# Attention values as the stationary operand in four column tiles, row sums taken by ScalarE, and the self heads first in each slot

## The diff under test

The values become the stationary operand (128x32) and the transposed probabilities stream past them (128 columns). The four heads of a group write to the four strips of 32 output partitions, so the output is transposed already: `soT` and `coT` take the place of `so`, `co` and `oT`, and the units `self_oT` and `cross_oT` are gone. The ones behind the values are gone; ScalarE sums while it makes the self exponentials (`accum_out`) and makes a second, short exponential of the 32 top scores of each cross row for its sum. VectorE takes the reciprocals, TensorE broadcasts and transposes them in eight small matmuls a slot (`row_scales`), ScalarE copies these to SBUF, and VectorE multiplies. All four heads of a unit are multiplied in one place (`values`), so there are five `PT` buffers instead of two, and `qT` holds two tiles instead of four. Within a slot the four self heads come first, then the four cross heads; all self maxima are taken in the middle of the slot, and all four self exponentials are in its second half.

```diff
-    if cross_tile(s) is not None:
-        last = cross_tile(s) == NT - 1
-        u[0 if last else 4].append(("cross_oT", cross_tile(s)))
     t = cross_out_tile(s)
     if t is not None:
         u[1 if t == NT - 1 else 5 if t == cross_tile(s) else 0].append(("cross_out", t))
     if x1_tile(s) is not None:
         u[1].append(("feed", "x1", x1_tile(s)))
     if self_tile(s) is not None:
-        u[2].append(("self_oT", self_tile(s)))
         u[3].append(("self_out", self_tile(s)))
     if x2_tile(s) is not None:
         u[7 if x2_tile(s) == NT - 1 else 4].append(("x2T", x2_tile(s)))
@@ -205,7 +202,7 @@
 
 def items(s):
 
-    return [("self" if k % 2 == 0 else "cross", k // 2) for k in range(CELLS)]
+    return [("self", j) for j in range(HG)] + [("cross", j) for j in range(HG)]
 
 
 def scored(s, which):
...
-        rr = sb("rr", [P, 2, HG])
-        so = sb("so", [P, D])
+        sums, rr, scale_rows = sb("sums", [P, 2, 2, HG]), sb("rr", [P, 2, HG]), sb("scale_rows", [P, 2, P])
+        top_exp = sb("top_exp", [P, ROUNDS * 8])
+        soT, coT = sb("soT", [P, NG, P]), sb("coT", [P, NG, P])
 
         cq_stack, ck_stack = sb("cq_stack", [P, NG, HG, P], F32R), sb("ck_stack", [P, NG, HG, S], F32R)
-        cv = sb("cv", [P, NT, H, HD + 1])
+        cv = sb("cv", [P, NT, H, HD])
         score_rows = wa[:].rearrange("p c n -> p (c n)").rearrange("p (k n) -> p k n", n=S)
         cS = [[score_rows[:, HG * k + j, :] for j in range(HG)] for k in range(2)]
         cW = [score_rows[:, 2 * HG + j, :] for j in range(HG)]
         top8 = sb("top8", [P, HG, ROUNDS, 8])
         cnb = [sb(f"cnb{k}", [P, HG]) for k in range(2)]
-        co = sb("co", [P, D])
-
-        oT = sb("oT", [P, NC, P])
         xres, x1n, rown = sb("xres", [P, D]), sb("x1n", [P, D]), sb("rown", [P, D])
         x1stat, x1mv, x1col = sb("x1stat", [P, 6]), sb("x1mv", [P, 2]), sb("x1col", [P, 4])
...
                     C.plan(name, t)
@@ -661,8 +670,8 @@
 
                     def out_of(which, m):
 
-                        at = 0 if which == "self" else 256
-                        return out_ps[(m if which == "self" else m + LAG) % 2][:, at:at + HG * (HD + 1)]
+                        at = 0 if which == "self" else P
+                        return out_ps[(m if which == "self" else m + LAG) % 2][:, at:at + P]
 
                     def bank_free(s):
 
@@ -682,28 +691,41 @@
                             n, p = NT, cS[m % 2][j]
                         free("turned_read", turned_read, label)
                         for k in range(n):
-                            mm = pe.transpose(turned_ps[C.parity("turned_full", label)][:, k * P:(k + 1) * P],
+                            mm = pe.transpose(turned_ps[C.bank_of(label)][:, k * P:(k + 1) * P],
                                               p[:, k * P:(k + 1) * P], ident[:])
                         mm.then_inc(turned_full, step("turned_full", label))
 
-                    def values(s, which, j):
+                    def values(s, which):
+
                         m = turned(s, which)
-                        label = (which, m, j)
-                        pe.wait_ge(turned_read, upto("turned_read", label))
-                        if j == 0:
-                            bank_free(s)
-                        pt = PT[C.parity("turned_full", label)]
+                        pe.wait_ge(turned_read, upto("turned_read", (which, m, HG - 1)))
+                        bank_free(s)
                         n, v = (m // NG + 1, sv) if which == "self" else (NT, cv)
                         o = out_of(which, m)
                         g = place(m)[0]
                         for k in range(n):
-                            mm = pe.matmul(o[:, j * (HD + 1):(j + 1) * (HD + 1)], pt[:, k * P:(k + 1) * P],
-                                           v[:, k, HG * g + j, :], start=k == 0, stop=k == n - 1)
-                        if j == HG - 1:
-                            if which == "self":
-                                mm.then_inc(so_full, step("so_full", m))
-                            else:
-                                mm.then_inc(co_full, step("co_full", m))
+                            for j in range(HG):
+                                pt = PT[C.turned_into((which, m, j))]
+                                mm = pe.matmul(o[j * HD:(j + 1) * HD, :], v[:, k, HG * g + j, :], pt[:, k * P:(k + 1) * P],
+                                               start=k == 0, stop=k == n - 1)
+                        if which == "self":
+                            mm.then_inc(so_full, step("so_full", m))
+                        else:
+                            mm.then_inc(co_full, step("co_full", m))
+
+                    def row_scales(s):
+
+                        m, c = s - 2, s - LAG - 2
+                        if not on(m) and not on(c):
+                            return
+                        pe.wait_ge(recip, upto("recip", s))
+                        bank_free(s - 1)
+                        for k, n in ((0, m), (1, c)):
+                            if on(n):
+                                for j in range(HG):
+                                    mm = pe.matmul(out_ps[s % 2][j * HD:(j + 1) * HD, (2 + k) * P:(3 + k) * P],
+                                                   rr[:, k, j:j + 1].to_broadcast([P, HD]), ident[:], start=True, stop=True)
+                        mm.then_inc(r_full, step("r_full", s))
 
                     def scores(s, which, j):
                         n = scored(s, which)
...
                         elif kind in ("cross_out", "self_out"):
                             w, b = (woT, D) if kind == "cross_out" else (wproj, 0)
                             if u[1] == 0:
                                 pe.wait_ge(wo_in if kind == "cross_out" else wproj_in, 16)
                             pe.matmul(ps[:], ones16[64:67, :], bias16[64:67, b:b + D], start=True, stop=False)
-                            pe.wait_ge(shared_read, upto("shared_read", ((kind[:-3] + "oT", u[1]), 0)))
+                            if kind == "self_out":
+                                pe.wait_ge(so_norm, upto("so_norm", NG * u[1] + NG - 1))
+                            else:
+                                pe.wait_ge(co_norm, upto("co_norm", NG * u[1] + NG - 1))
                             for c in range(NC):
-                                mm = pe.matmul(ps[:], oT[:, c, :], w[:, c, :], start=False, stop=c == NC - 1)
+                                mm = pe.matmul(ps[:], (soT if kind == "self_out" else coT)[:, c, :], w[:, c, :], start=False,
...
@@ -837,22 +856,20 @@
                             mm = turn(ps, lambda c: feed[n % RING][:, c * P:(c + 1) * P])
                         mm.then_inc(shared_full, step("shared_full", u))
 
-                    last, started = None, None
+                    started = None
                     pe.wait_ge(consts, 9)
-                    pe.wait_ge(v_ones, 2)
                     for s in slots:
                         for n, ((which, j), cell) in enumerate(zip(items(s), cells(s))):
                             if turned(s, which) is not None:
                                 probs(s, which, j)
                             if scored(s, which) is not None:
                                 scores(s, which, j)
-
-                            active = turned(s, which) is not None or scored(s, which) is not None
-                            if last is not None and (active or last[:2] != (s, items(s)[(n + 1) % CELLS][0])):
-                                values(*last)
-                                last = None
-                            if turned(s, which) is not None:
-                                last = (s, which, j)
+                            if n == 0 and turned(s - 1, "cross") is not None:
+                                values(s - 1, "cross")
+                            if n == 1:
+                                row_scales(s)
+                            if n == HG and turned(s, "self") is not None:
+                                values(s, "self")
                             for u in cell:
                                 unit(u, s, u == started)
...
@@ -923,9 +940,14 @@
                     def copy_turned(s, which, j):
                         m = turned(s, which)
                         label = (which, m, j)
-                        k, n = C.parity("turned_full", label), (m // NG + 1) * P if which == "self" else S
+                        n = (m // NG + 1) * P if which == "self" else S
                         act.wait_ge(turned_full, upto("turned_full", label))
-                        act.activation(PT[k][:, 0:n], turned_ps[k][:, 0:n], ACT.Copy).then_inc(
+                        held = C.held_by(label)
+                        if held is not None and held[0] == "self":
+                            act.wait_ge(so_full, upto("so_full", held[1]))
+                        elif held is not None:
```

(127 more changed lines are left out.)

22 lines of the change are left out of this document (11 added, 11 removed).

## What the kernel has to compute

```python
x = x + attn(layernorm(x))             # causal self attention, 16 heads of 32
x = x + xattn(layernorm(x), ctx)       # cross attention, softmax over the top 32 scores of each row
x = x + ffn(layernorm(x))              # quantized gate, up and down, 2048 wide
# attn:  q, k normed per head; softmax(q k^T * scale + causal mask) v, then @ W_proj + b_proj
# xattn: scores = Q K^T * scale; w = softmax(top_k(scores, 32)); (w V[top]) @ Wo.T + bo
# ffn:   down(silu(gate(x)) * up(x)), weights rounded to -1, 0, 1 and rows to 255 levels
```

## Baseline

| | before |
|---|---|
| timed runs, us | 650.19, 632.66, 623.83 (median 632.66) |
| profiled execution, us | 621.69 |
| its span on the slowest core, us | 618.3 (the cores: 609.4 to 618.3) |
| TensorE (PE) busy, us | 531.3 (86%) |
| VectorE (DVE) busy, us | 453.4 (73%) |
| ScalarE (ACT) busy, us | 329.6 (53%) |
| GpSimd (POOL) busy, us | 229.8 (37%) |
| chain that ended last | PE 52%, DVE 24%, issue 8%, ACT 7%, POOL 5% |
| mean granted TensorE clock, by die | 0.773 and 0.794 |

### One profiled run, no edit

The page is one execution under the profiler, slowest core; times in us unless marked ns, Lnnn a source line. Parts: engine busy times, 40 slices in busy tenths (PEclk is TensorE's granted clock), DMA queues, the critical chain, the costliest instruction groups (busy, mean ns, idle before and its releaser), DMA issues.

```text
span 618.3 us, 7616 instructions; the slowest of 8 cores (609.4 to 618.3 us)
## 1 busy us (share of the span) xinstructions
PE 531.3 (86%) x2270; PEld 351.1 (57%) x2270; DVE 453.4 (73%) x1021; ACT 329.6 (53%) x629; POOL 229.8 (37%) x305
## 2 busy tenths in 40 slices
PE   0789999999989999999998999998479775588875
PEld 0235544465555777767666778766366554456423
DVE  5323654453899979796898396999979999997261
ACT  1035343254675767848493757756166754456241
POOL 2163013140054344443161513357163536438301
PEclk9999998799888585555796555778667878588796
DMA  7971668532330415222122210001021200010000
GB/s 218 335 264 44 184 196 245 147 105 55 101 119 18 154 36 164 75 86 89 66 69 85 77 45 0 1 2 34 1 53 34 51 2 17 0 36 19 17 34 17
DMA packets 23239, 50.86 MB, mean 82 GB/s; under 512 B 5024, under 2 KB 13216, under 8 KB 19360
## 3 DMA queue, kind: packets, MB, share of 16 engines
q1 hardware_dynamic: 23200, 50.39, 27.6%
HBM read 38.82 MB, written 3.15 MB: 68 GB/s over the span
## 4 chain that ended last, share of the span: by engine, by line
PE 52%; DVE 24%; issue 8%; ACT 7%; POOL 5%; SPq 1%; DMA 1%; DVEq 0%; POOLq 0%
PE bank L761 11%; DVE wa L1027 11%; PE bank L700 11%; DVE top L1022 9%; PE bank L719 8%; PE bank L685 6%; PE bank L798 4%; PE bank L825 3%; PE bank L733 3%; PE bank L816 2%; ACT mlp L991 2%; DMA bias<-bsplit 1%; PE bank L728 1%; PE bank L721 1%; POOL wa L1401 1%
## 5 line engine op out<-in xcount | busy, mean ns | idle before, releaser
L1027 DVE MATCH_REPLACE8 wa<-top,wa 128x512 f32<-128x512 f32 x256 | 171.1, 676 | 0.0
L1022 DVE MAX8 top<-wa 128x8 f32<-128x512 f32 x256 | 163.6, 680 | 0.0
L1401 POOL TENSOR_TENSOR wa<-wa 128x512 f32<-128x512 f32 x64 | 80.2, 1274 | 75.9 <-ACT wa L956 75.7
L928 ACT ACTIVATE PT<-bank 128x512 f32<-128x512 f32 (+3 forms) x128 | 66.1, 518 | 64.4 <-PE bank L685 64.1
L700 PE MATMUL bank<-cv,PT 128*128 128x33 f32 x512 | 87.1, 324 | 9.5 <-ACT PT L928 9.5
L700 PEld LDWEIGHTS bank<-cv,PT 128*128 128x128 f32 x512 | 87.0, 252 | 12.4 <-ACT PT L928 11.1
L719 PE MATMUL bank<-kT,qT 32*128 32x128 f32 (+3 forms) x128 | 65.6, 598 | 0.0
L700 PEld LDWEIGHTS bank<-sv,PT 128*128 128x128 f32 x320 | 60.5, 257 | 7.6 <-ACT PT L928 4.7
L700 PE MATMUL bank<-sv,PT 128*128 128x33 f32 x320 | 57.3, 320 | 3.3 <-ACT PT L928 3.3
L685 PE MATMUL bank<-ident,wa 128*128 128x128 f32 x256 | 52.8, 344 | 1.6 <-POOL wa L1401 1.6
L956 ACT ACTIVATE wa<-wa,cnb 128x512 f32<-128x512 f32 x64 | 43.0, 725 | 14.7 <-DVE wa L1027 14.6
(11 more groups left out here) (134 smaller groups left out, 771.7 us busy)
## 6 DMA issues: line engine op xcount, KB each, us to landing
stage<-in_mlp SPq DMA_DIRECT2D x24, 1024.0 KB, 6.9
ck_stack<-part SPq DMA_DIRECT2D x64, 64.0 KB, 2.0
wa<-in_wa SPq DMA_DIRECT2D x4, 768.0 KB, 9.6
cq_stack<-part SPq DMA_DIRECT2D x64, 48.0 KB, 2.0
late<-x_rows SPq DMA_DIRECT2D x8, 256.0 KB, 2.9
late<-in_x SPq DMA_DIRECT2D x4, 256.0 KB, 12.9
mlp<-in_ctx_t SPq DMA_DIRECT2D x1, 1024.0 KB, 10.0
mlp<-in_wck SPq DMA_DIRECT2D x1, 1024.0 KB, 12.0
```

Of the source, the lines that this page charges most:

```text
L928: act.activation(PT[k][:, 0:n], turned_ps[k][:, 0:n], ACT.Copy).then_inc(turned_read, step("turned_read", label))
L1022: dve.max(top8[:, j, r, :], src).then_inc(topk, step("topk", (c, r, "max", j)))
L1027: dve.match_replace(cW[j], top8[:, j, r, :], src, REPLACED).then_inc(topk, step("topk", (c, r, "replace", j)))
L1401: pool.tensor_tensor(cS[m % 2][j], cS[m % 2][j], cW[j], ALU.subtract).then_inc(cprob, step("cprob", (m, j)))
```

## Forecast, written ahead of the run

TensorE paced 180 to 420 us, with VectorE's 205 us as floor (at most 35 us to gain); VectorE paced 420 to 540. From about 624 us, less 20 there and about 1 at the end: 604 us, range 588 to 628.

## On the chip

New time over old: 1.012, so slower.

The changed kernel took 630.25 us (median of 10 runs, 625.57 to 638.57), the kernel before in the same comparison 623.68 us (median of 10, 618.35 to 650.19). The ratio is 1.012, with a 95% interval of 1.008 to 1.016: a little slower, by less than 2%.

A forecast was written before the change was run, and what follows sets the result against it.

The forecast's parts named there:

- The order of the heads: Within a slot, a self exponential needs VectorE's maxima by the fifth cell; a limit on the gain, given no separate price.
- The four strips overlap, and TensorE loses about 50 us between 180 and 420 us: Value matmuls on TensorE: 121 overlapping groups take 36 us, 54 less; scales give back 7, dropped transposes return some 4.
- The strongest way to the other side: Strips don't overlap, adding 25 to 35 us on TensorE: some 645 us; chance of slower by over 2% is 0.14.
- VectorE's waits shrink but don't go: From 180 to 420 us, waits for L700 (31.0 us) and score copies (26.1 us) shrink, gaining 20 us.
- ScalarE has room: ScalarE gains 64 small exponentials but is busy for only 162.75 of 240 us between 180 and 420 us.
- Nothing changes from 420 to 540 us: VectorE, with the top-32 search, is busy for 113.61 of 120 us and sets the pace; no gain counted there.

## Review

### Why the prediction was wrong

The main cause: TensorE's work did shrink, but VectorE sets the pace of the slots, and its wait at the start of each slot doubled, from 28.0 us for the finished outputs to 56.8 us (means over the cores), almost all of it for the row scales that ScalarE copies. Two variants of the changed kernel show that this wait is time. With VectorE's multiplication by the scales moved later in its program and nothing else changed, the wait for the scales fell from 53.5 to about 15 us, and the kernel took 609.8 to 613.4 us instead of 625.6 to 632.1 us; on the same four cores of one chip the median was 606.8 instead of 618.7 us. With the scales made half a slot earlier instead, the wait fell to 4.9 us and its one run with no core at a lower clock took 603.05 us, about what was forecast for the change; its cores with a granted clock of 0.786 or more had a median of 597.9 us, where no core of the changed kernel took less than 615.1. Each gain is more than the 6.6 us by which the change was slower. The order of the heads and the short exponentials have a part, below.

- *The four strips overlap, and TensorE loses about 50 us between 180 and 420 us.* The overlap and the total are right: 229.79 us of busy time became 177.61, 52 us less. The terms met it partly by luck. The values take 25.4 us there, where 36 were forecast (121 groups of four instructions, at 0.21 us each and not 0.3). The row scales take 7.4 us, where 7 were forecast, but as 32 groups at 0.23 us and not 24 at 0.3. Against the 11 us more that the values gave stand the other instructions of TensorE, which took 144.9 us, before 139.5, though the output transposes (4.6 us, forecast as 4) are gone. The Trainium skill says of strips, in "TensorE: Matmul & The Clock Gate", section "Measured speedup vs the span model", that three 32-column tiles run 2.38 times as fast as one after the other. The trace agrees that they overlap: with four strips of 128 streamed columns, 32 of the new instructions took 1.08 us, 0.135 us for four, where one 128-column transpose beside them took 0.15 us. No run has the same matmuls without overlap, so the factor itself wasn't measured.
- *The strongest way to the other side is that the four strips don't overlap, with some 645 us.* They overlapped, and the kernel was slower all the same, by another way. That VectorE's waits could grow wasn't weighed.
- *VectorE's waits shrink but don't go: 20 us gained.* This is the step that failed. The prediction named the path of the scales, VectorE to TensorE to ScalarE to VectorE, and gave it no price. The wait for the self scores shrank (26.8 to 21.2 us), that for GpSimd's differences too (14.1 to 0.9 us), but the wait at the normalisation rose by 28.8 us and 11.2 us came new for the short exponentials. All waits together rose by 12.9 us where they were to fall by 20. (The sum has a slip as well: 623.8 less 20 and less the 1 us at the end is 603 us, and not 604, which changes nothing.)
- *ScalarE has room, since it is busy for 162.75 of 240 us.* Wrong as a reason. Its share of busy time says nothing of when its turn comes: the copy of the scales stood behind exponentials, copies and a weight conversion, and VectorE waited 8.58 us in one slot for a copy of 0.43 us. With the 64 short exponentials left out the kernel took 614.2 to 616.9 us.
- *Nothing changes from 420 to 540 us.* VectorE got 106.53 us of work done there, before 113.61 (108.2 and 112.9 as means over the cores). It now waits there for the short exponentials (6.0 us) and the scales (4.9 us), in the stretch where it was idle for only 6 us before.
- *The order of the heads.* The prediction had it only as a limit on the self exponentials, which need VectorE's maxima by the fifth cell. Put alone into the kernel before, the new order cost about 17 us or 3% (629.5 against 612.0 us, medians of the cores with the highest clocks), with VectorE's wait for self scores up from 26.8 to 52 us on the two cores with the highest clocks of the profiled run. In the changed kernel the old order saved 6 us by the median of the cores not held to a lower clock and 10 by the slowest of them, though the mean granted clock was higher by 0.05. So the order costs the changed kernel as much as the whole loss of 6.6 us, but less than the scales. That the shorter TensorE work pays for the rest of the order's cost is how the 17 and the 6 us may be read; no run shows it.

By the medians of such cores, against some 619 us for the changed kernel, the early scales take 21 us, the late multiplication 12, leaving out the short exponentials 9 and the old order 6. These don't add up, as several of them shorten the same waits, and no two were tried in one kernel.

### What to carry to other kernels

When a change takes work off one engine and puts a value on a path through three engines, price the path by where each step stands in its engine's program, not by the engines' busy shares: the copy took 0.43 us and the wait for it 8.58 us. Then start such a path as early as its inputs allow (half a slot earlier was worth some 20 us here), or put the instruction that waits for it late in the program of the engine that sets the pace. Choose that place anew when the path changes: the same move that gained 2% in the changed kernel cost 2.6% in the kernel before. And let the forecast name the waits of the pace-setting engine one by one, with a price for those that the change adds.

### What the runs showed of the hardware

A sum taken with `accum_out` is an instruction of its own on ScalarE. The view of ScalarE's groups in the changed kernel:

```profile
L980 ACT ACTIVATE wa<-wa,cnb 128x512 f32<-128x512 f32 x64 | 46.6, 728 | 21.2 <-DVE wa L1076 21.1
...
L989 ACT ACTIVATE top_exp<-top,cnb 128x32 f32<-128x32 f32 x64 | 20.7, 324 | 0.0
...
L989 ACT ACTIVATION_READ_ACCUMULATOR top_exp<-top,cnb 128x1 f32 x64 | 13.0, 204 | 0.0
L966 ACT ACTIVATION_READ_ACCUMULATOR sP<-sP,snb 128x1 f32 x64 | 12.9, 201 | 0.0
L1000 ACT ACTIVATE scale_rows<-bank 128x128 f32<-128x128 f32 (+1 forms) x24 | 7.7, 319 | 11.4 <-PE bank L726 11.3
```

Each read of the accumulator takes 0.20 us, 25.9 us for the 128 of them, and an exponential of 32 values takes 0.32 us where one of 512 takes 0.73 us.

The f32 matmuls of the values show as two instructions each in the profile (256 matmuls of the program for the cross heads, x512 in the view) and an f32 transpose as one (256 of the program, x256), so the counts of the two can't be compared as they stand. The 485 "matmuls" that were counted between 180 and 420 us in the kernel before are instructions, of about half as many matmuls.

The mean granted clock moved with the order of the work. The changed kernel with its heads in the old order, with the same count of value matmuls, was granted 0.81 to 0.86 on its cores in its two undisturbed runs, the changed kernel 0.73 to 0.80 in its profiled run. No run here separates what in the order does that.
